# Expert results added into one zeroed row per token by accumulating scatters, instead of two plain rows that are summed at the end

### What does this kernel compute?

```python
def _L0_ffn_ref(x, gate_w, gate_b, w1, b1, w2, b2):
    HIDDEN, FFN, N_EXPERTS, TOP_K = (128, 512, 8, 2)
    ...
    logits = x_flat @ gate_w.T + gate_b
    top_w, sel = jax.lax.top_k(logits, TOP_K)
    rw = jax.nn.softmax(top_w, axis=-1)
    combine = jnp.sum(jax.nn.one_hot(sel, N_EXPERTS, dtype=x.dtype) * rw[..., None], axis=1)
    h = jax.nn.gelu(jnp.einsum('th,ehf->tef', x_flat, w1) + b1, approximate=False)
    y = jnp.einsum('tef,efh->teh', h, w2) + b2
    out = jnp.einsum('te,teh->th', combine, y)
    return out.reshape(B, S, H)
x = L0_attn_x
xn = _layernorm(x, axis=-1)
s = _L0_attn_ref(xn, ...)
g = _silu(_L0_ffn_ref(xn, ...))
x = x + s * g
```

### What was edited?

`y_d` gets one row per token (and 256 spare rows) in place of two. SyncE fills it with zeros in 33 transfers of 256 rows, ahead of the zeroing of the pad tiles of `xs_d`. The scatters of a tile become transfers that add to the row; their destination is the token, or, for a row that only fills up a tile, a spare row of its own place in the tile. As two tiles can hold the same token, a tile's scatters wait until both scatters of the tile before have landed. The final sum loads one result per token, eight buffers deep, and the VectorE add of the two results goes.

```diff
--- before.py
+++ after.py
@@ -23,6 +23,8 @@
 WROW = W1W + W2W
 LG = 4
 LB = 4
+LY = 8
+YR = TOK + ES * P
 NLN = NT // LG
 NZ = NE + NET - TOK * TOPK // ET
 NPAIR = NT // 2
@@ -73,7 +75,8 @@
     c["rev"] = np.broadcast_to(NE - np.arange(NE), (P, NE))
     c["elt"] = np.broadcast_to((np.arange(NE)[None, :] < np.arange(NE)[:, None]).reshape(1, -1), (P, NE * NE))
     tok = np.arange(NT)[None, :] * P + part[:, None]
-    c["dest"] = np.stack([tok - TOPK * TOK, tok + TOK - TOPK * TOK], -1).reshape(P, -1)
+    c["dest"] = np.stack([tok + 1, tok + 1], -1).reshape(P, -1)
+    c["spare"] = TOK + 1 + part[:, None] + P * np.arange(ES)[None, :]
     c["gidx"] = np.broadcast_to(np.arange(NET), (P, NET))
     c["dump"] = np.broadcast_to(NET + np.arange(NZ), (P, NZ))
     late = ("cos", "sin", "cdecs", "kept", "hmask", "causal", "heads")
@@ -122,7 +125,7 @@
     xn_d = dram("xn_d", (TOK, DM))
     xnT_d = dram("xnT_d", (P, TOK))
     xs_d = dram("xs_d", ((NET + NZ) * ET, ROW))
-    y_d = dram("y_d", (TOPK * TOK, DM))
+    y_d = dram("y_d", (YR, DM))
 
     def by_tile(a):
         return a.rearrange("(t p) d -> p t d", p=P)
@@ -213,12 +216,13 @@
         ya = place(ES, DM)
         yb = place(EB, ES, DM)
         mt = sb("mt", [P, EB, ES, 2])
+        yt = sb("yt", [P, EB, ES])
         yi = sb("yi", [P, EB, ES], u32)
 
         place = places(work)
-        ly = place(LB, TOPK, LG, DM)
+        ly = place(LY, LG, DM)
         lo = place(LB, LG, DM)
-        lu, lg = place(2, LG, DM), place(2, LG, DM)
+        lg = place(2, LG, DM)
 
         BK = [ctx.enter_context(nc.psum_tensor(f"bank{i}", [P, 512], f32)) for i in range(8)]
         BS, BST, BA, BB, BR = BK[0:4], BK[4], BK[5], BK[6], BK[7]
@@ -283,6 +287,8 @@
 
 
             eng.wait_ge(sem("zeros_ready"), 1)
+            with eng.Fori(0, YR // (ES * P)) as j:
+                eng.dma_start(y_d[ds(j * ES * P, ES * P), :].rearrange("(s p) d -> p s d", p=P), zero[:, :, 0:DM]).then_inc(sem("y_zeroed"), 16)
             eng.wait_ge(sem("zero_tiles"), 1)
             with eng.Fori(0, NZ) as j:
                 g = eng.value_load(zt[0:1, ds(j, 1)], min_val=0, max_val=NET + NZ - 1)
@@ -344,28 +350,19 @@
                 for s in range(ES):
                     eng.wait_ge(sem(f"results_sent{b}{s}"), 16 * NET // EB)
 
-            def last_loads(i, b):
-                n = LB * i + b
-                if due(n - LB + 1):
-                    eng.wait_ge(sem("experts_added"), n - LB + 1)
-                for k in range(TOPK):
-                    eng.dma_start(ly[:, b, k], by_tile(y_d)[:, ds(n * LG + k * NT, LG), :]).then_inc(sem(f"results_in{b}"), 16)
-
-            def last_store(n, b):
+            def last_load(n):
+                if n >= LY:
+                    eng.wait_ge(sem("silu_kept"), n - LY + 1)
+                eng.dma_start(ly[:, n % LY], by_tile(y_d)[:, n * LG:(n + 1) * LG, :]).then_inc(sem(f"results_in{n % LY}"), 16)
+
+            for n in range(LY):
+                last_load(n)
+            for n in range(NLN):
+                b = n % LB
                 eng.wait_ge(sem("out_kept"), n + 1)
-                eng.dma_start(by_tile(out)[:, ds(n * LG, LG), :], lo[:, b]).then_inc(sem(f"out_stored{b}"), 16)
-
-            for b in range(LB):
-                last_loads(0, b)
-
-            def body(i):
-                for b in range(LB):
-                    last_store(LB * i + b, b)
-                    last_loads(i + 1, b)
-
-            turns(eng, NLN // LB - 1, body)
-            for b in range(LB):
-                last_store(NLN - LB + b, b)
+                eng.dma_start(by_tile(out)[:, n * LG:(n + 1) * LG, :], lo[:, b]).then_inc(sem(f"out_stored{b}"), 16)
+                if n + LY < NLN:
+                    last_load(n + LY)
             for b in range(LB):
                 eng.wait_ge(sem(f"out_stored{b}"), 16 * NLN // LB)
 
@@ -401,14 +398,18 @@
             turns(eng, NPAIR // QPS, body)
 
 
-            def give(g, b):
-
+            def give(i, b):
+
+                g = EB * i + b
                 eng.wait_ge(sem("weighted"), g + 1)
+                before = i if b == 0 else i + 1
+                for s in range(ES):
+                    if due(16 * before):
+                        eng.wait_ge(sem(f"results_sent{(b - 1) % EB}{s}"), 16 * before)
                 eng.sem_inc(sem("weighted_seen"), 1)
                 for s in range(ES):
                     eng.indirect_dma_start(y_d, bass.IndirectOffsetOnAxis(ap=yi[:, b, s:s + 1], axis=0),
-                                           yb[:, b, s, :], None, bounds_check=TOPK * TOK - 1,
-                                           oob_is_err=False).then_inc(sem(f"results_sent{b}{s}"), 16)
+                                           yb[:, b, s, :], None, compute_op=ALU.add).then_inc(sem(f"results_sent{b}{s}"), 16)
 
             def add_beta(n):
                 t = ds(n * LG, LG)
@@ -416,9 +417,10 @@
                                   ALU.add).then_inc(sem("s_biased"), 1)
 
             eng.wait_ge(sem("s_kept"), NPAIR)
+            eng.wait_ge(sem("y_zeroed"), 16 * YR // (ES * P))
             def body(i, more=True):
                 for b in range(EB):
-                    give(EB * i + b, b)
+                    give(i, b)
                 if more:
                     add_beta(i)
 
@@ -561,15 +563,11 @@
             body(NET // EB - 1, EB - 1)
 
 
-            def body(i):
-                for b in range(LB):
-                    n, par = LB * i + b, b % 2
-                    eng.wait_ge(sem("experts_added"), n + 1)
-                    if due(n - 1):
-                        eng.wait_ge(sem("s_times_silu"), n - 1)
-                    eng.activation(lg[:, par], lu[:, par], ACT.Silu).then_inc(sem("silu_kept"), 1)
-
-            turns(eng, NLN // LB, body)
+            for n in range(NLN):
+                eng.wait_ge(sem(f"results_in{n % LY}"), 16 * (n // LY + 1))
+                if n >= 2:
+                    eng.wait_ge(sem("s_times_silu"), n - 1)
+                eng.activation(lg[:, n % 2], ly[:, n % LY], ACT.Silu).then_inc(sem("silu_kept"), 1)
 
 
         @block.vector
@@ -832,7 +830,9 @@
                     if due(16 * i):
                         eng.wait_ge(sem(f"results_sent{b}{s}"), 16 * i)
                 eng.wait_ge(sem("meta_kept"), g + 1)
-                eng.tensor_scalar(yi[:, b], mt[:, b, :, 0], float(TOPK * TOK), None, ALU.add).then_inc(sem("dest_kept"), 1)
+                eng.scalar_tensor_tensor(yt[:, b], mt[:, b, :, 0], 0.0, T("spare"), ALU.is_equal, ALU.mult).then_inc(sem("pads_marked"), 1)
+                eng.wait_ge(sem("pads_marked"), g + 1)
+                eng.scalar_tensor_tensor(yi[:, b], yt[:, b], -1.0, mt[:, b, :, 0], ALU.add, ALU.add).then_inc(sem("dest_kept"), 1)
                 eng.wait_ge(sem("layer2"), g + 1)
                 eng.wait_ge(sem(f"expert_weights{b}"), 16 * (i + 1))
                 if due(g):
@@ -856,35 +856,16 @@
             body(NET // EB - 1, EB - 2)
 
 
-            def add_experts(i, off):
-                n, b, par = LB * i + off, off % LB, off % 2
-                eng.wait_ge(sem(f"results_in{b}"), 16 * TOPK * (i + off // LB + 1))
-                if due(n - 1):
-                    eng.wait_ge(sem("silu_kept"), n - 1)
-                eng.tensor_tensor(lu[:, par], ly[:, b, 0], ly[:, b, 1], ALU.add).then_inc(sem("experts_added"), 1)
-
-            def add_in(i, b, more=True):
-                n, par = LB * i + b, b % 2
-                if more:
-                    add_experts(i, b + 1)
-                t = ds(n * LG, LG)
-                eng.wait_ge(sem("silu_kept"), n + 1)
-                eng.tensor_tensor(s_all[:, t, :], lg[:, par], s_all[:, t, :], ALU.mult).then_inc(sem("s_times_silu"), 1)
-                eng.wait_ge(sem("s_times_silu"), n + 1)
-                if due(16 * i):
-                    eng.wait_ge(sem(f"out_stored{b}"), 16 * i)
-                eng.tensor_tensor(lo[:, b], by_tile_of(xall)[:, t, :], s_all[:, t, :], ALU.add).then_inc(sem("out_kept"), 1)
-
             eng.wait_ge(sem("x_again"), 16 * NLN)
             eng.wait_ge(sem("s_biased"), NLN)
-            add_experts(0, 0)
-            def body(i):
-                for b in range(LB):
-                    add_in(i, b)
-
-            turns(eng, NLN // LB - 1, body)
-            for b in range(LB):
-                add_in(NLN // LB - 1, b, b + 1 < LB)
+            for n in range(NLN):
+                t = slice(n * LG, (n + 1) * LG)
+                eng.wait_ge(sem("silu_kept"), n + 1)
+                eng.tensor_tensor(s_all[:, t, :], lg[:, n % 2], s_all[:, t, :], ALU.mult).then_inc(sem("s_times_silu"), 1)
+                eng.wait_ge(sem("s_times_silu"), n + 1)
+                if n >= LB:
+                    eng.wait_ge(sem(f"out_stored{n % LB}"), 16 * (n // LB))
+                eng.tensor_tensor(lo[:, n % LB], by_tile_of(xall)[:, t, :], s_all[:, t, :], ALU.add).then_inc(sem("out_kept"), 1)
 
 
         @block.tensor
```

### What did one profiled run look like?

One profiled execution on the slowest core, in us unless ns is written; L12 is line 12 of the kernel. 1 busy time (PEld: TensorE's weight loads), 2 busy tenths in 40 slices (PEclk: granted clock), 3 DMA queues, 4 the chain that ended last, 5 costly groups with the idle time before them and its releaser, 6 DMA issues.

```text
span 699.2 us, 24485 instructions
## 1 busy us (share of the span) xinstructions
PE 558.2 (80%) x8812; PEld 487.9 (70%) x8812; DVE 411.7 (59%) x1027; ACT 315.8 (45%) x862; POOL 305.5 (44%) x358
## 2 busy tenths in 40 slices
PE   1995668877989788868867999999999999999000
PEld 0895456666777567747645999999999999998000
DVE  2995599766999879968861333333333334332476
ACT  0332246435566545545533544544544554554121
POOL 2000000542777767666400565656665666665100
PEclk9999989888999999989997999999999999999655
DMA  7994013295333333332240777777777777773698
GB/s 228 280 305 146 8 56 96 64 259 139 108 103 107 95 97 113 103 96 85 80 139 9 247 245 239 247 247 244 255 246 240 245 246 248 246 244 108 168 306 246
DMA packets 129911, 122.02 MB, mean 175 GB/s; under 512 B 15398, under 2 KB 113201, under 8 KB 129728
## 3 DMA queue, kind: packets, MB, share of 16 engines
q1 hardware_dynamic: 117120, 100.49, 46.5%
q0 software_dynamic: 8704, 17.06, 7.4%
q10 hardware_dynamic: 4032, 3.67, 1.9%
HBM read 46.77 MB, written 32.83 MB: 114 GB/s over the span
## 4 chain that ended last, share of the span: by engine, by line
PE 68%; issue 9%; DVE 8%; ACT 7%; DMA 5%; SPq 2%; POOL 0%; DVEq 0%; ACTq 0%; POOLq 0%
PE bank L1097 18%; PE bank L1106 18%; PE bank L984 5%; PE bank L999 5%; ACT qz L466 3%; PE bank L962 3%; PE bank L945 3%; DMA work<-y_d 3%; PE bank L1018 3%; PE bank L971 3%; PE bank L1087 2%; PE bank L907 2%; ACT qk L460 2%; PE bank L936 2%; PE bank L915 1%
## 5 line engine op out<-in xcount | busy, mean ns | idle before, releaser
L409 POOL DMA_INDIRECT y_d<-work,yi x144 | 140.5, 976 | 144.6 <-DVE work L845 112.1
L392 POOL DMA_INDIRECT xs_d<-rows,sidx x128 | 127.2, 993 | 58.3 <-issue 31.0
L1097 PE MATMUL bank<-work 128*128 128x256 f32 x576 | 139.3, 386 | 2.8 <-ACT work L550 2.4
L1106 PE MATMUL bank<-work 128*128 128x128 f32 x1152 | 140.7, 275 | 0.5 <-DVE work L840 0.5
L840 DVE TENSOR_TENSOR work<-bank,work 128x256 f32<-128x256 f32 x72 | 30.6, 425 | 184.7 <-PE bank L1106 184.7
L1106 PEld LDWEIGHTS bank<-work 128*128 128x128 f32 x1152 | 134.7, 192 | 0.8 <-DVE work L840 0.7
L1097 PEld LDWEIGHTS bank<-work 128*128 128x128 f32 x576 | 105.7, 194 | 15.3 <-issue 2.6
L550 ACT ACTIVATE work<-bank,work 128x256 f32<-128x256 f32 x288 | 112.8, 481 | 0.4 <-PE bank L1097 0.4
L466 ACT ACTIVATE qz<-bank,tab 128x256 f32<-128x256 f32 x128 | 50.2, 475 | 100.2 <-PE bank L971 97.6
L543 ACT ACTIVATE work<-bank 128x256 f32<-128x256 f32 x72 | 27.7, 384 | 137.9 <-PE bank L1087 137.9
L783 DVE TENSOR_TENSOR xall<-bank,tab 128x512 f32<-128x512 f32 x128 | 79.0, 679 | 0.0
(11 more groups left out here) (120 smaller groups left out, 745.1 us busy)
## 6 DMA issues: line engine op xcount, KB each, us to landing
work<-stage SPq DMA_DIRECT2D x72, 578.0 KB, 3.5
work<-xs_d SPq DMA_DIRECT2D x72, 132.0 KB, 3.1
rows<-xn_d SPq DMA_DIRECT2D x64, 128.0 KB
work<-y_d SPq DMA_DIRECT2D x32, 256.0 KB, 4.0
work<-in_x SPq DMA_DIRECT2D x16, 256.0 KB, 3.9
xn_d<-work SPq DMA_DIRECT2D x16, 256.0 KB, 3.4
xnT_d<-work SPq DMA_DIRECT2D x16, 256.0 KB, 3.4
xall<-in_x SPq DMA_DIRECT2D x16, 256.0 KB, 3.6
```

The source lines that it names most:

```text
L392: eng.indirect_dma_start(xs_d, bass.IndirectOffsetOnAxis(ap=sidx[:, par, j:j + 1], axis=0), rows[:, par, a, k, :], None).then_inc(sem(f"ro ...
L409: eng.indirect_dma_start(y_d, bass.IndirectOffsetOnAxis(ap=yi[:, b, s:s + 1], axis=0), yb[:, b, s, :], None, bounds_check=TOPK * TOK - 1, ...
L1097: mm(BS[c][:, par * ET:(par + 1) * ET], wb[:, b, c * P:(c + 1) * P], xT[:, par], start=True, stop=True).then_inc(sem("layer1"), 1)
L1106: ins = mm(bank[:, s * DM:(s + 1) * DM], hT[:, par, c, s * P:(s + 1) * P], wb[:, b, W1W + c * DM:W1W + (c + 1) * DM], start=(c == 0), stop ...
```

### What were the times without the change?

| | us |
|---|---|
| Median of three runs | 699.89 |
| Lowest and highest run | 687.99, 707.46 |
| The profiled execution's own time | 701.03 |
| Span of the profiled execution | 699.2 |

### What was predicted before the run?

TensorE bounds the expert stage at 3.73 us per tile; GpSimd's ring of about 5.6 us was to become the bound. Sum: 700 + 135 - 15 = 820 us, range 765 to 890 us.

### What happened to the run time?

New time over old: 1.264, so slower.

| | before | after |
|---|---|---|
| Median, us | 695.31 (4 runs) | 877.66 (4 runs) |
| Lowest and highest run, us | 687.99, 707.46 | 872.91, 880.89 |
| Span of the profiled execution, us | 699.2 | 879.1 |

The change makes the kernel slower: ratio 1.264, 95% interval 1.256 to 1.272.

The account below looks back on a forecast made before the run.

Parts of the forecast that it names:

- The end: After the expert stage: 16 of 48 transfers of 256 KB and one VectorE add per turn go, -15 us.
- a ring of restart, two issues and landing: GpSimd's scatters in the expert stage: each tile waits for the landing before, about 5.6 us against 3.73 us, +135 us.
- the length of one turn: Scatters of one tile in the expert stage: 5.0 us before adding, about 5.6 us with it.
- landing to first issue: GpSimd's restart in the expert stage, from the released wait to the tile's first scatter issue: 0.85 us.
- first to second issue: GpSimd in the expert stage, from one scatter issue of a tile to the next: 1.28 us.
- second issue to landing: A tile's second scatter in the expert stage: 2.9 us median plain landing, 2.1 to 4.3 us, before the price for adding.
- The price of adding within the landing: Expert-stage scatters: reading the row in HBM before writing it, estimated at 0.3 to 1.5 us.
- The zeroing: Ahead of the expert stage: zeroing the token rows (4.3 MB) falls where transfers run at 44 GB/s, counted as 0 us.

### Why the time rose by 26%, and what of the prediction held

**The main cause.** Two tiles can hold the same token and so add into the same row; to keep them apart, the changed kernel makes each tile's two scatters wait for the landing of the tile before. That turned a transfer whose landing nobody needed for four tiles into the step that paces the expert stage: 6.45 us a tile instead of 3.71 us, over 72 tiles +197.5 us. The end became 17.1 us shorter. Together 180 us, the difference of the two profiled spans (699.2 and 879.1 us).

**Shown by a square of runs.** The wait and the adding were each taken out alone and both together, all with the new, shorter final sum. Length of the expert stage, first result scatter to last landing, and time of the kernel:

| | plain scatters | adding scatters |
|---|---|---|
| not ordered | 267.1 us (kernel 682.6 us) | 288.6 us (kernel 710.6 us, with twice the zeroing) |
| each tile waits for the one before | 387.2 us (kernel 791.0 us) | 464.6 us (kernel 877.7 us) |

The wait alone costs +120.1 us, adding alone +21.5 us, and the two together 55.9 us more than their sum. Seen from the changed kernel, dropping the wait gives back 176.0 us of the stage and dropping the adding 77.4 us. The wait is the main cause; without it adding costs little, because GpSimd's longer issues then take 4.0 us a tile, little more than TensorE's 3.73 us.

**The direction and the mechanism** of the prediction held: a ring of restart, two issues and landing, longer than TensorE's pace, with all engines backed up behind GpSimd. The forecast was 820 us, range 765 to 890 us; the measured 878 us lie 58 us above it, inside the range.

**The step that was mis-sized is the length of one turn**, put at 5.6 us:

| term | predicted, us | measured, us |
|---|---|---|
| landing to first issue | 0.85 | 0.88 |
| first to second issue | 1.28 | 1.85 |
| second issue to landing | 2.9 + 0.6 for adding | 3.7 |
| one turn | 5.6 | 6.45 |

(3.7 us is what is left of 6.45 after the other two, and also the mean of the landings on the chain.) Two terms were too small. The issue was taken at the price of a plain one, but GpSimd needs 1.55 us to issue an adding scatter against 0.96 us for a plain one: 0.57 us of the 0.85 us missing. The landing of a plain scatter was taken at its median in the kernel before, 2.9 us; with plain scatters in the same ring it was 3.3 us. The price of adding within the landing, put at 0.6 us, was about 0.45 us (3.3 us plain, 3.7 us adding). 72 x (6.45 - 5.6) = 61 us is the distance between forecast and measurement, but for 2 us at the end.

**What adding costs in the ring:** 464.6 - 387.2 = 77.4 us, 1.07 us a tile. The last scatter of each run, with no load beside it, shows the parts: the first packet starts 1.53 us after the start of the issue plain and 2.12 us adding, 0.57 us after the issue's end both times, and the packets then run for 0.35 us plain and 0.75 us adding. So the data move only after the issue, both longer issues of a tile lie on the ring (2 x 0.59 = 1.18 us), and moving the rows takes 0.4 us more; the last turns took 6.0 us adding and 4.4 us plain. In mid-stage this difference of 1.6 us is not reached, because the adding scatter's packets there start sooner after its issue: on average 0.8 us after the end of the second issue, against 1.6 us for a plain one. Why they do is open. Outside the ring nearly all of this is hidden, and so the two causes together cost more than their sum.

**The landing among other traffic.** With the weight loads of the changed kernel cut from 578 to 16 KB a tile, the turn fell from 6.45 to 6.06 us, and the kernel took 847.0 us: about 28 us of the stage are due to these loads. With plain scatters in the same ring the landing was about 3.3 us in mid-stage, and 2.2 us for the last scatter, which has no load beside it. The Trainium skill, page "DMA: Bandwidth & Descriptors", section "Anatomy of one DMA", puts most of the roughly 2 us of a small transfer down to the receipt from the target memory. The 2.1 to 2.2 us of a plain last scatter agree in size, but not in their parts: 1.53 us of them pass before the first packet starts, and only some 0.3 us between the end of the last packet and the landing; the measurement decides, though a receipt may also be hidden within the packets' own times. The same section calls descriptor generation small; if the issue is what it takes, the rows differ: 0.96 us plain and 0.59 us more adding.

**The wait cannot simply be dropped.** The Trainium skill, the same page, section "Rules for kernel authors", says that an adding transfer reads its destination and writes it later, so that another write in between is lost, and asks to wait for the earlier transfer's semaphore. No run here had two adding transfers to one row in flight together, so this is not shown here; the unordered runs gave each result a row of its own.

**The end** went as forecast: 16 of 48 transfers of 256 KB gone, -17.1 us against a forecast of -15 us. With plain, unordered scatters and the same amount of zeroing, which leaves the shorter end as the main difference, the kernel took 682.6 us, 1.2% under the kernel before (0.6 to 1.8%). That is about half of the 17 us. Where the rest goes is open; the part ahead of the expert stage varies from execution to execution (369 to 385 us in the profiled ones with 33 transfers of zeros or none).

**The zeroing** was forecast to cost nothing, and its 33 transfers did not delay the row scatter (126.2 us against 126.8 us before). With 68 they did, measured with plain, unordered scatters: the row scatter began at 158 us instead of 127 us, the first result scatter at 394.6 us instead of 379.7 us, and the kernel took 690.9 us instead of 682.6 us. There was room, but not much.

### What carries over to other kernels?

Before replacing independent writes by ones that add into a shared place, write down the ring that the needed order makes (restart, every issue, landing) and compare it with the pace of the stage: a landing that nobody waited for was free here, and one that the next issue waited for was paid on each tile. Price every term by the new instruction, the issue too, and not by the old one's row. A shorter final pass of 17 us does not pay for even 0.3 us a tile over 72 tiles.

### What did the runs show of the hardware?

- An indirect scatter of 128 rows of 512 bytes took GpSimd 0.96 us to issue plain and 1.55 us adding. The plain one moved in 16 packets of 4096 bytes, the adding one in 128 packets of 512 bytes, and together these kept each of the 16 DMA engines busy for about 0.2 us plain and 0.65 us adding, by the records of the packets.
- Landing counted from the start of the issue, for the last scatter with no weight loads beside it: 2.1 to 2.2 us plain, 3.2 to 3.3 us adding. 0.59 us of the difference is the longer issue, and 0.4 us the longer run of its packets.
- Where GpSimd waited for a landing before the next scatter, 0.8 to 0.9 us passed from landing to the start of the issue, with plain and adding scatters alike.
- The TensorE clock granted in the expert stage was 1.00 (its upper level, 2.4 GHz) where TensorE was busy throughout and 0.91 on average where it stood still for 29% of the time. TensorE was not on the chain that paced the stage there, so no time is put down to the clock.
